# Key rows through SyncE's queue, attribute copies on ScalarE's queue, and a new order of layer 1's transfers in a four-layer graph network

**Trace summary.** How to read it: one execution, slowest core, us unless ns; L and a number is a source line. 1 busy time by engine, 2 the same in 40 slices (tenths; PEclk the granted TensorE clock), 3 DMA queues, 4 the chain that set the end, 5 groups by cost and what they waited for, 6 DMA issues and landing times. The chain is left out here.

```text
span 12048.8 us, 162077 instructions
## 1 busy us (share of the span) xinstructions
PE 11123.5 (92%) x60354; PEld 10159.8 (84%) x60354; DVE 8243.6 (68%) x11412; ACT 6699.3 (56%) x6601; POOL 8274.8 (69%) x8260
## 2 busy tenths in 40 slices
PE   4999769887899999998999899989999899989997
PEld 3999657776899999997888788878888788878886
DVE  4777547776788888886666566656666566656666
ACT  1444324444888888884555355544555355545554
POOL 3777756665666666664777677767777677767776
PEclk9999889998899999998999899989999899989998
DMA  5333132222433333331222222222222222222222
GB/s 194 96 97 97 53 57 65 72 66 70 127 84 88 85 88 84 88 84 48 86 89 84 60 86 84 89 73 72 86 84 86 64 84 84 85 64 87 84 84 68
DMA packets 591892, 1002.50 MB, mean 83 GB/s; under 512 B 175006, under 2 KB 433819, under 8 KB 572811
## 3 DMA queue, kind: packets, MB, share of 16 engines
q1 hardware_dynamic: 286667, 704.61, 16.4%
q0 software_dynamic: 288992, 294.48, 12.2%
q10 hardware_dynamic: 15936, 0.65, 0.1%
HBM read 622.64 MB, written 418.90 MB: 86 GB/s over the span
## 5 line engine op out<-in xcount | busy, mean ns | idle before, releaser
L1983 POOL DMA_INDIRECT l3g<-TQ,srcs x4480 | 4461.1, 996 | 1653.8 <-issue 1030.0
L2101 PE MATMUL ps<-qs,oh 128*128 128x384 f32 (+1 forms) x26880 | 5538.4, 359 | 0.0
L2101 PEld LDWEIGHTS ps<-qs,oh 128*128 128x128 f32 x26880 | 4877.4, 190 | 75.9
L2265 DVE TENSOR_REDUCE l3g<-ps 128x32 f32<-128x416 f32 x3360 | 1918.0, 584 | 2043.3 <-PE ps L2101 2017.5
L2188 ACT CAST oh<-nd 128x1536 fp32r<-128x1536 bf16 x1120 | 1654.4, 1477 | 1735.4 <-DVE nd L2261 1735.4
L1852 PE MATMUL ps<-l2mm,l2oh 128*128 128x408 f32 (+1 forms) x12544 | 2390.3, 352 | 24.4 <-DVE l2mm L1924 24.4
L1852 PEld LDWEIGHTS ps<-l2mm,l2oh 128*128 128x128 f32 x12544 | 2333.1, 189 | 64.4 <-DVE l2mm L1924 25.2
L1836 POOL DMA_INDIRECT l2g<-Y,place x1568 | 1597.5, 1019 | 814.7 <-DVE l2mm L1924 398.1
L1924 DVE TENSOR_TENSOR l2mm<-l2hl,psv 128x1768 fp32r<-128x1768 f32 x784 | 1532.2, 1992 | 262.0 <-PE ps L1852 258.2
L1867 ACT ACTIVATE l2oh<-l2far,l2one 128x512 fp32r<-128x512 f16 x1568 | 1135.2, 724 | 293.1 <-PE ps L1852 290.7
L1026 POOL DMA_INDIRECT l0g<-T,srcs x896 | 968.5, 1081 | 440.5 <-issue 226.2
(11 more groups left out here) (358 smaller groups left out, 8858.0 us busy)
## 6 DMA issues: line engine op xcount, KB each, us to landing
W<-l3o SPq DMA_DIRECT2D x140, 1792.0 KB, 5.8
mneg<-KG SPq DMA_DIRECT2D x280, 384.0 KB, 3.4
l3g<-TQ,srcs POOLq DMA_INDIRECT x4480
l3t<-AT SPq DMA_DIRECT2D x140, 448.0 KB, 3.8
W<-l1o SPq DMA_DIRECT2D x28, 952.0 KB, 4.4
l0e<-U_a SPq DMA_DIRECT2D x28, 896.0 KB, 4.6
S<-RX SPq DMA_DIRECT2D x49, 512.0 KB, 5.0
W<-l0e SPq DMA_DIRECT2D x28, 896.0 KB, 3.7
```

The costliest lines, as they stand in the source:

```text
L1983: e.indirect_dma_start(G3[s][:, j, :], None, TQ, bass.IndirectOffsetOnAxis(ap=srcs[:, c * C + j:c * C + j + 1], axis=0)).then_inc(z3[f"g{s ...
L2101: x_ = e.matmul(ps[k % 3][:, 0:32 * n], OH[k // SB][:, g, 128 * (k % SB):128 * (k % SB) + 128], QS[:, p, 32 * n0:32 * (n0 + n)], start=Fal ...
L2265: e.tensor_reduce(G3[r // KP % 3][:, C - KP + r % KP, :], ps[r % KP % 3][:, 0:32 * PH].rearrange("p (h f) -> p f h", f=32), AXX, ALU.max). ...
```

**Old kernel.**

| what | value |
|---|---|
| median of three runs | 12057.83 us |
| profiled execution, its own time | 12050.81 us |
| its span | 12048.8 us |
| TensorE matmul busy | 11123.5 us (92%) |
| VectorE busy | 8243.6 us (68%) |
| ScalarE busy | 6699.3 us (56%) |
| GpSimd busy | 8274.8 us (69%) |
| mean granted TensorE clock | 0.958 |
| first key-row copy on ScalarE, last one, first key load of layer 0, first pick of layer 0 | 50.9, 153.6, 163.3, 175.2 us |
| bytes moved per us, 20 to 130 us | 329 to 347 GB/s, DMA share 0.98 or more |
| packets from 55 to 80 us | attributes' queue 128 packets, 8.19 MB; key rows' queue 126 packets, 0.03 MB |
| packets from 100 to 115 us | attributes' queue 98 packets, 4.90 MB; key rows' queue 97 packets, 0.02 MB |
| last busy TensorE before layer 1 / 49 scatters of layer 1 | about 1421 us / 1544.0 to 1605.1 us |
| store of NH issued | 1515.9 us |
| layer 1, 1700 to 2100 us: TensorE busy, granted clock | 361.4 of 400 us, 0.96 to 0.97 |
| layer 0, 200 to 1200 us: TensorE busy, granted clock | all of it, 1.00 |
| one scan of layer 1 (line 1547), 28 in all | starts 1648.1 to 2934.3 us |

**Computes.**

```python
x = _layernorm(x + _L0_gnn_ref(x, edge_attr_32, eps, src, dst), axis=-1)
x = _layernorm(x + _L1_gnn_ref(x, beta, src, dst), axis=-1)
x = _layernorm(x + _L2_gnn_ref(x, edge_index, edge_attr_2, weight, root_weight, bias), axis=-1)
x = _layernorm(x + _L3_gnn_ref(x, edge_index, edge_attr_16, edge_W, ..., lin_b), axis=-1)

def _L0_gnn_ref(node_feat, edge_feat, eps, src, dst):
    m = jax.nn.relu(node_feat[src] + edge_feat)
    neigh = jax.ops.segment_sum(m, dst, num_segments=node_feat.shape[0])
    return (1.0 + eps[0]) * node_feat + neigh

def _L1_gnn_ref(feat, beta, src, dst):
    norm_h = feat / jnp.maximum(jnp.linalg.norm(feat, axis=-1, keepdims=True), EPS)
    e = beta[0] * jnp.sum(norm_h[src] * norm_h[dst], axis=-1)
    p = jnp.exp(e - jax.ops.segment_max(e, dst, num_segments=N)[dst])
    p = p / jax.ops.segment_sum(p, dst, num_segments=N)[dst]
    return jax.ops.segment_sum(feat[src] * p[:, None], dst, num_segments=N)
```

**Patch.** The attribute copies move from SyncE to ScalarE and begin only when the keys, the sources and X are loaded. The 32-feature attributes go in four quarters with a semaphore each, so that layer 0 waits for the first quarter alone; the 2-feature ones follow the first quarter, the 16-feature ones come last. The key rows get 13 buffers, ScalarE only copies, and SyncE stores. In layer 1 GpSimd scatters as soon as the normalised rows are made and gathers K0 afterwards; SyncE loads the first keys before the tables' stores and, in a chunk, all three key blocks before the store of the chunk before; ScalarE issues the weights' loads piecewise, two pieces a chunk from chunk 1 on; VectorE's fill of the first chunk comes after its last pick.

```diff
-            q_ktb = [sb(ph, f"qktb{i}", [128, 128], F16) for i in range(2)]
+            q_ktb = [sb(ph, f"qktb{i}", [128, 128], F16) for i in range(13)]
...
-            e.dma_start(own("a32", 64), ea32.rearrange("(a b) f -> a (b f)", a=64)).then_inc(s_a32, 16)
-            e.dma_start(pad("a32"), zer[0:64, 0:352]).then_inc(s_a32, 16)
-            e.dma_start(own("a16", 64), ea16.rearrange("(a b) f -> a (b f)", a=64)).then_inc(s_a16, 16)
+
+        def attributes_s(e):
+            e.wait_ge(od["keys"], 32)
+            e.wait_ge(s_srcs, 16)
+            e.wait_ge(s_xin, 16)
+            e.wait_ge(s_const, 9)
+
+            def quarter(b):
+                w = 32 * J // QUARTERS
+                to, fro = (v[0:127 * J, :].rearrange("(p j) f -> p (j f)", p=127)[:, w * b:w * (b + 1)]
+                           for v in (U["a32"], ea32))
+                for p0, p1 in ((0, 112), (112, 127)):
+                    e.dma_start(to[p0:p1, :].rearrange("p (a w) -> p a w", a=4),
+                                fro[p0:p1, :].rearrange("p (a w) -> p a w", a=4)).then_inc(s_a32[b], 16)
+
+            to, fro = (v[127 * J:E, :].rearrange("(a b) f -> a (b f)", a=16) for v in (U["a32"], ea32))
+            e.dma_start(to, fro).then_inc(s_a32[0], 16)
+            e.dma_start(pad("a32"), zer[0:64, 0:352]).then_inc(s_a32[0], 16)
+            quarter(0)
+            e.dma_start(own("a2", 80), ea2.rearrange("(a b) f -> a (b f)", a=80)).then_inc(s_a2, 16)
+            e.dma_start(pad("a2"), zer[0:64, 0:22]).then_inc(s_a2, 16)
+            for b in range(1, QUARTERS):
+                quarter(b)
+            e.dma_start(own("a16", 320), ea16.rearrange("(a b) f -> a (b f)", a=320)).then_inc(s_a16, 16)
             e.dma_start(pad("a16"), zer[0:64, 0:176]).then_inc(s_a16, 16)
...
-                if i >= 2:
-                    e.wait_ge(kg[f"rows_w{i % 2}"], 16 * (i // 2))
-                e.copy(q_ktb[i % 2][0:w, :], ps[i % 2][0:w, 0:128]).then_inc(kg["rows_c"], 1)
+                e.copy(q_ktb[i][0:w, :], ps[i % 2][0:w, 0:128]).then_inc(kg["rows_c"], 1)
+
+        def key_rows_sp(e):
+            for i in range(13):
+                w = min(128, J - 128 * i)
                 e.wait_ge(kg["rows_c"], i + 1)
-                e.dma_start(KG[128 * i:128 * i + w, :], q_ktb[i % 2][0:w, :]).then_inc(kg[f"rows_w{i % 2}"], 16)
+                e.dma_start(KG[128 * i:128 * i + w, :], q_ktb[i][0:w, :]).then_inc(kg["rows_w0"], 16)
+            e.wait_ge(kg["rows_w0"], 16 * 13)
...
         def layer1_g(e):
-            e.wait_ge(z1["hatd"], 16)
-            e.indirect_dma_start(K0[:, :], None, NH, ...)
+            e.wait_ge(z1["hat"], 1)
             e.wait_ge(s_zeroed, 16 * 49)
             for k in range(NC):
                 e.indirect_dma_start(S0, ..., nd[:, k, :], None).then_inc(z1["starts"], 16)
+            e.wait_ge(z1["hatd"], 16)
+            e.indirect_dma_start(K0[:, :], None, NH, ...)
...
+            keys(0)
+            keys(1)
             e.wait_ge(z1["tab"], 2)
             e.dma_start(node_view(T1), NB[:, 0:NC, 0:33]).then_inc(z1["tabd"], 16)
             e.wait_ge(z1["hat"], 1)
             e.dma_start(node_view(NH), nd[:, :, :]).then_inc(z1["hatd"], 16)
-            keys(0)
-            keys(1)
...
-            e.wait_ge(z1["starts"], 16 * NC)
-            start_load(0)
             for c in range(NCH):
-                keys(NB1 * c + 2)
+                for b in (2, 3, 4):
+                    keys(NB1 * c + b)
                 if c:
                     store(c - 1)
-                keys(NB1 * c + 3)
+                else:
+                    e.wait_ge(z1["starts"], 16 * NC)
+                    start_load(0)
                 if c + 1 < NCH:
                     start_load(c + 1)
-                keys(NB1 * c + 4)
...
-            weights3_s(e)
+            weights = weights3_s(e)
...
                 for g in range(PG):
                     widen(NB1 * c + 3, g)
+                    if c and g % 2:
+                        next(weights, None)
...
-                    if k == 19:
+                    if k == (19 if c else KP - 1):
                         fill(c)
```

More of the change, by code:

```diff
@@ L54 @@
 N2 = J // C2
+QUARTERS = 4
 R2 = 8
@@ L360, in program @@
         s_dst, s_src, s_x = sem("dst_loaded"), sem("src_loaded"), sem("x_loaded")
-        s_a32, s_a16, s_a2 = sem("a32_loaded"), sem("a16_loaded"), sem("a2_loaded")
+        s_a32 = [sem(f"a32_loaded_{b}") for b in range(QUARTERS)]
+        s_a16, s_a2 = sem("a16_loaded"), sem("a2_loaded")
         s_pads, s_zeroed = sem("pad_rows_stored"), sem("starts_zeroed")
@@ L382, in program @@
         hi = Named(sem, "hist", "split oh used cnted base first zero")
-        kg = Named(sem, "pickkeys", "split rows_t rows_c rows_w0 rows_w1 e t c w placed cell")
+        kg = Named(sem, "pickkeys", "split rows_t rows_c rows_w0 e t c w placed cell")
         z0 = Named(sem, "l0", "g0 g1 e0 e1 kb0 kb1 parts ob oh ne pk red added relu mask scan lay o0 o1")
@@ L470, in inputs_sp, with attributes_here @@
                 e.dma_start(w[NE:NE + 16, :], zer[0:16, 0:w.shape[1]]).then_inc(s_pads, 16)
-            e.dma_start(own("a32", 64), ea32.rearrange("(a b) f -> a (b f)", a=64)).then_inc(s_a32, 16)
-            e.dma_start(pad("a32"), zer[0:64, 0:352]).then_inc(s_a32, 16)
-            e.dma_start(own("a16", 64), ea16.rearrange("(a b) f -> a (b f)", a=64)).then_inc(s_a16, 16)
+        def attributes_s(e):
[19 more added lines that the diff above has]
+            e.dma_start(own("a16", 320), ea16.rearrange("(a b) f -> a (b f)", a=320)).then_inc(s_a16, 16)
             e.dma_start(pad("a16"), zer[0:64, 0:176]).then_inc(s_a16, 16)
-            e.dma_start(own("a2", 64), ea2.rearrange("(a b) f -> a (b f)", a=64)).then_inc(s_a2, 16)
-            e.dma_start(pad("a2"), zer[0:64, 0:22]).then_inc(s_a2, 16)
+        def attributes_here(e):
+            for b in range(QUARTERS):
+                e.wait_ge(s_a32[b], 32 if b else 64)
         def zeros_sp(e, k):
@@ L539, in key_rows_s @@
                 e.wait_ge(kg["rows_t"], i + 1)
-                if i >= 2:
-                    e.wait_ge(kg[f"rows_w{i % 2}"], 16 * (i // 2))
-                e.copy(q_ktb[i % 2][0:w, :], ps[i % 2][0:w, 0:128]).then_inc(kg["rows_c"], 1)
+                e.copy(q_ktb[i][0:w, :], ps[i % 2][0:w, 0:128]).then_inc(kg["rows_c"], 1)
+        def key_rows_sp(e):
+            for i in range(13):
+                w = min(128, J - 128 * i)
                 e.wait_ge(kg["rows_c"], i + 1)
-                e.dma_start(KG[128 * i:128 * i + w, :], q_ktb[i % 2][0:w, :]).then_inc(kg[f"rows_w{i % 2}"], 16)
-            e.wait_ge(kg["rows_w0"], 16 * 7)
-            e.wait_ge(kg["rows_w1"], 16 * 6)
+                e.dma_start(KG[128 * i:128 * i + w, :], q_ktb[i][0:w, :]).then_inc(kg["rows_w0"], 16)
+            e.wait_ge(kg["rows_w0"], 16 * 13)
         def digits_sp(e, r, lob):
@@ L747, in sort_sp @@
             e.wait_ge(s_src, 32)
-            e.wait_ge(s_a32, 32)
+            attributes_here(e)
             e.wait_ge(s_a16, 32)
@@ L1051, in load @@
                     e.wait_ge(z0[f"o{c % 2}"], 16 * (c // 2))
+                if c == 0:
+                    e.wait_ge(s_a32[0], 64)
+                elif c % (NCH // QUARTERS) == 0:
+                    e.wait_ge(s_a32[c // (NCH // QUARTERS)], 32)
                 e.dma_start(E0[c % 2][:, :, :], slots(U["a32"], c * C, C)).then_inc(z0[f"e{c % 2}"], 16)
@@ L1259, in layer1_g @@
         def layer1_g(e):
-            e.wait_ge(z1["hatd"], 16)
-            e.indirect_dma_start(K0[:, :], None, NH, bass.IndirectOffsetOnAxis(
-                ap=k0i[:, 0:1], axis=0)).then_inc(z1["k0"], 16)
+            e.wait_ge(z1["hat"], 1)
             e.wait_ge(s_zeroed, 16 * 49)
@@ L1266, in layer1_g @@
                                      nd[:, k, :], None).then_inc(z1["starts"], 16)
+            e.wait_ge(z1["hatd"], 16)
+            e.indirect_dma_start(K0[:, :], None, NH, bass.IndirectOffsetOnAxis(
+                ap=k0i[:, 0:1], axis=0)).then_inc(z1["k0"], 16)
             e.wait_ge(z1["tabd"], 16)
@@ L1629, in layer1_v @@
             e.wait_ge(s_zeroed, 16 * 49)
-            for done, n in ((s_a32, 32), (s_a16, 32), (s_a2, 32), (s_pads, 48), (s_x, 64)):
+            attributes_here(e)
+            for done, n in ((s_a16, 32), (s_a2, 32), (s_pads, 48), (s_x, 64)):
                 e.wait_ge(done, n)
@@ L1727, in weights3_s @@
                                     .rearrange("k f -> f k")).then_inc(w3["loaded"], 16)
+                    yield
                 for j in range(8):
                     e.dma_start(EWT[:, l, 16 * j:16 * j + 16], eW[l].rearrange("a b -> b a")).then_inc(w3["loaded"], 16)
+                yield
                 e.dma_start(EB[:, l:l + 1], eb[l].rearrange("(a b) -> a b", b=1)).then_inc(w3["loaded"], 16)
@@ L2412, in sync @@
                 meet_sort(e, 2)
+            key_rows_sp(e)
             meet(e, 1)
@@ L2425, in scalar @@
         def scalar(e):
+            attributes_s(e)
```

**Estimate beforehand.** VectorE and TensorE were taken to bound layer 1's chunk together. 12 (program start) + 28 (layer 1's start) + 105 (its chunks) = 145 us less, and some 10 for smaller packets, gave 11903 us, range 11830 to 11965.

**Effect.** Change in run time: -1.2%.

The changed kernel takes 11908.44 us (median of 4 runs, 11907.23 to 11909.66) against 12057.44 us of the kernel before (4 runs): 149.0 us less, ratio 0.9875 with a 95% interval of 0.9863 to 0.9888. The profiled execution has a span of 11907.4 us.

What follows compares the result with a forecast made beforehand.

Steps and rivals of the forecast that it cites:

- the start of the program: Ahead of layer 0: key rows land when the attributes end, the meeting comes near 151 instead of 163 us, 12 us less.
- layer 1's start: Start of layer 1: GpSimd's scatters and first gathers set it and begin near 1516 instead of 1544 us, 28 us less.
- the chance of smaller packets: Attribute copies ahead of layer 0: if packets are 12.5 KB, picks begin 42 us earlier; counted as some 10 us more.
- The key wait in layer 1's chunks: Layer 1's chunks: VectorE's 4.5 us key wait is mostly on the path; 3.8 us in 28 chunks, 105 us less.
- Weights between the casts, the way to a slower kernel: Layer 1: 95 us of weight issues all show, against 40 us gained at the starts, 12113 us; chance of slower 0.02.
- the first case: Ahead of layer 0: attribute packets stay about 50 KB, so most key rows land near 145 us; 12 us less, two thirds.

**Why the prediction was right.**

The prediction gave 11903 us, 11830 to 11965; 11908.4 us was measured. The main cause is the order of SyncE's queue in layer 1: a chunk's key loads had stood behind the store of the chunk before, which waits for the end of that chunk's scans, and now they stand ahead of it. That alone, put into the kernel before, took 102.8 us off (12057.9 to 11955.1), and taken out of the changed kernel it gave 102.8 us back (11908.4 to 12011.3). It is 69% of the 149.0 us.

The nearness of the number is in part luck. The sum was 12 us for the start of the program, 28 for layer 1's start, 105 for its chunks and 10 for the chance of smaller packets. The packets did not get smaller, and layer 1's start gave about 10 us more than its 28, so two errors cancelled. Without both the forecast would have been 11913 us, still well inside the range.

**The key wait in layer 1's chunks, forecast 105 us: right.** The step was that VectorE's wait of 4.5 us a chunk for keys is mostly on the path, because TensorE idles about as long behind VectorE; 3.8 us in each of 28 chunks (106.4 us, taken as 105). A chunk went from 47.69 to 43.85 us, 3.84 us less. The rows behind the step were less even than it said: VectorE had waited 60.9 us in 52 waits for TensorE, TensorE 41.1 us in 33 for VectorE's takes. TensorE's wait fell from 41.1 to 21.7 us in 400 us, and its granted clock rose from 0.96 to 0.97 to 1.00 (2.4 GHz). The prediction named the clock only as something that may rise, and priced nothing for it. It is a good part of the gain: over 26 chunks TensorE's idle time fell by 59.6 us, and the same matmuls took 40.1 us less. The clock was 1.00 in the changed kernel and also with the new key order alone, and with the key order alone taken out of the changed kernel it was 0.97 and 0.96 again.

**Layer 1's start, forecast 28 us: right in mechanism, 10 us too small.** The step was that ScalarE's 94.9 us of weight issues go off the start, and that GpSimd's scatters and gathers, freed of a wait of 40.0 us, set it then. From the store of layer 1's first table (T1) to the scan that opens chunk 1 the trace shows 38.0 us less, and two runs with and without this part (11955.1 with the key order alone, 11919.1 with all of layer 1's changes) differ by 36.0 us. I took only the earlier start of the scatters, as if they had set the start before as well. They had not. With the weights put back ahead of the chunks, and the scatters early, this stretch took 183.7 us, no less than the 180.4 us of before; with the weights spread and the scatters late it took 166.7 us, and with both parts 142.5 us. So ScalarE's issues had set the start before, and the 13.7 us that spreading them brings by itself come on top of the 24.2 us that the earlier scatters are worth then. (Two kernels with the same order have this stretch within 0.4 us of each other: 180.4 and 180.8, 142.5 and 142.8.) In the total the scatters put back late cost 23.3 us and the weights put back ahead 42.9 us.

**Weights between the casts, the way to a slower kernel: not borne out.** With all 205 loads issued ahead a chunk took 43.83 us, with them spread 43.85. ScalarE was busy for 194.3 of 400 us; its casts waited 196.0 us for VectorE there and 12.1 us behind issues.

**The start of the program, forecast 12 us at two thirds and 42 at one third: the first case, with 10.7 us by the run without it, 7.7 in the trace.** The step was that the DMA engines take packets from the queues in turn, so that 256-byte key-row packets can't overtake large attribute packets however many buffers they have. The packets stayed at 49.6 KB, although the diff writes a row of 50 KB in four contiguous pieces, and the two queues passed 133 and 135 packets in 20 us. The page "DMA: Bandwidth & Descriptors" of the Trainium skill, section "Queues, rings and completion order", says that an engine goes round its queues at packet granularity; these counts agree. With strips of 12.5 KB the key rows' packets passed at 23 instead of 6.8 a microsecond, which makes 5.5 instead of 19 us for a store of 128 packets. Whether the picks would then begin 42 us earlier was not shown: in the kernel with these strips issuing them held ScalarE for 81 us, and it took 11904.3 us.

The rows left over did go out when the attributes ended, but not by 151 us, as forecast: layer 0's first key load was issued at 157.7 instead of 163.3 us. With 13 buffers alone, in the kernel before, it was issued at 152.6 us and the kernel took 15.4 us less, more than the whole part. Two things share that. The meeting before had waited for VectorE's split of the destination keys until 163.2 us, 9.4 us behind the last store, and the buffers let this work go ahead. And the changed kernel starts its attribute copies 3.4 us later (19.5 against 16.1 us): from 142 to 146 us they still move 1.16 MB, where with the buffers alone they are done. That the later start of the copies explains all of these 5 us was not tested by itself.

**Where the rest of this part's worth was.** The attribute copies are needed over 28 chunks but stood in one block ahead of the key rows. Issuing only the first quarter at first, and the others during layer 0, took 80.8 us off the changed kernel (11827.6 us), with 20 small strips as well as with 4 bursts (11828.1 us). Issuing them in one burst at the start of layer 0 took off only 26.8 us. These kernels, unlike the changed one, do not serve edges that arrive unsorted: the branch that sorts would wait for copies not yet issued.

**What to carry to other kernels.**

In a queue that one engine issues in program order, a load must not stand behind a store that waits for the end of a computation; look for a short wait that comes back once a chunk, and check that both bounding engines idle behind each other; here 3.84 of 4.5 us a chunk were gain, in part through TensorE's clock. A transfer of many small packets beside a bulk copy is slowed by the copy's packet size (19 us for 128 packets beside 49.6 KB, 5.5 us beside 12.5 KB), and more buffers don't shorten it, so ask first whether the bulk must run at that moment, and issue it piecewise where its consumer is. When a wait is taken off a start, compute the end of both rows, that of the old releaser and that of the next one (here ScalarE's 205 issues, and GpSimd's 49 scatters and 32 gathers), rather than subtracting a wait of either.

**What the runs showed of the hardware that I had not expected.**

- Issuing is not always short. ScalarE's 33 copies of attribute strips, 31.07 to 112.37 us, held it for 81 us, while the 14 issues of the changed kernel from 19.5 us on took 10 us; the tenth 32 KB store beside the attributes took 38.4 us to issue. Four contiguous pieces in the access pattern did not change the packets (49.6 KB).
- Three bursts of 6.2 MB and one of 12.5 MB beside a running layer 0, instead of strips of 12.5 KB packets, changed the total by 0.5 us, although its key loads share the DMA engines with them. One burst of 31 MB at its first chunk gave back about 57 us; TensorE stood still from 140 to 160 us, and the granted clock there was 0.50 (1.2 GHz).
- In layer 1 the granted clock rose from a mean of 0.96 to 0.97 to 1.00 when TensorE's busy time went from 361.4 to 378.3 of 400 us. 5610 matmuls took 1117.5 us at 0.96 and 5616 took 1077.4 us at 1.00, so 40.1 of the 99.7 us by which these 26 chunks shortened were the clock's.
